# Last attention, end of a quarter: fifth tile's copies ahead of the sines, transposes ahead of the cosines, running mean ahead of the first features

## The diff under test

The change alters the order of events, and puts two pieces of work under other events. On ACT the copies of the fifth tile's features (k = 4) now come ahead of the sines. The transposes of quarter p+2 (PE and ACT) come ahead of the cosines. On DVE the running mean of quarter p+2 comes ahead of the first chunk of quarter p+1. The exponential of the widths stays under "widths". The residual on DVE now follows the additions of "hidden" instead of the running mean, for all four quarters, so also for the first two, whose preparation stands ahead of the loop.

```diff
@@ -346,6 +346,8 @@
             p, k = divmod(x, NJ)
             if x < NT:
                 events.append(("features", x))
+            if p + 1 < NP and k == 4:
+                events.append(("sines", p + 1))
             if x < NT and k in (0, 2):
                 events.append(("chunk", 3 * p + 1 + k // 2))
             if 1 <= x <= NT:
@@ -354,11 +356,12 @@
                 events.append(("retrieved", x - 2))
             if p + 1 < NP:
                 events += [[("hidden", p + 1)], [("tokens", p + 1, 0)], [("tokens", p + 1, 1)],
-                           [("widths", p + 1), ("sines", p + 1)], [("weights", p + 1), ("cosines", p + 1)],
-                           [("chunk", 3 * p + 3)]][k]
+                           [("widths", p + 1)], [("weights", p + 1)], []][k]
             if p + 2 < NP:
                 events.append([("gathered", p + 2), ("centre", 1, p + 2), ("variance", 1, p + 2),
                                ("normalize", 1, p + 2), ("transpose", 1, p + 2), ("mean", p + 2)][k])
+            if p + 1 < NP:
+                events += [[], [], [], [], [("cosines", p + 1)], [("chunk", 3 * p + 3)]][k]
             for p in range(NP):
                 for n, name in enumerate((("centre", 2), ("variance", 2), ("normalize", 2), ("transpose", 2),
                                           ("product", 0), ("centre", 3), ("variance", 3), ("transpose", 3))):
@@ -1716,9 +1719,8 @@
                     tokens_out(x, event[2])
                     if event[2]:
                         squash(x)
-                elif kind == "widths":
+                elif kind == "sines":
                     window(x)
-                elif kind == "sines":
                     sines(x)
                 elif kind == "cosines":
                     cosines(x)
@@ -2207,9 +2209,9 @@
                     routed(x)
                 elif kind == "mean":
                     running_mean(x)
-                    residual(x)
                 elif kind == "hidden":
                     hop_hidden(x)
+                    residual(x)
                 elif kind == "widths":
                     widths(x)
                 elif kind == "weights":
```

## The program it belongs to

```python
h1, ctx = gelu(cat(x, pp) @ hop_w1 + b), cumsum(x @ kce_w + kce_b, axis=1)
ao = (h1 @ hop_w2 + hop_b2).reshape(B, L, H, P + 1)
center, width = tanh(ao[..., :P]) * PI, sigmoid(ao[..., -1:]) * 2 + 0.1
weights = exp(-0.5 * deltas ** 2 / (width ** 2 + 1e-6))
oc, os_ = cos(center + deltas * 0.1), sin(center + deltas * 0.1)
...                                   # mem1_cos, mem1_sin: running sums over the tokens
storage_in = cat(x, ctx / pos)        # ctx / pos: the running mean
st_ph = tanh(gelu(storage_in @ ksk_w1 + ksk_b1) @ ksk_w2 + ksk_b2) * PI
key_ph = tanh(x @ cpe_w + cpe_b) * PI
...                                   # sines and cosines of st_ph and key_ph, gated sums
out = x + (layernorm(mh_out + kv_ret) @ out_w + out_b)
```

## The kernel as it stood

| what | value |
|---|---|
| time, median of 3 runs | 1290.22 us (1290.09 to 1290.66) |
| the profiled execution: its own time, its span | 1287.64 us, 1285.9 us |
| busy over the span: PE, DVE, ACT, POOL | 92%, 60%, 50%, 41% |
| 960 to 980 us: PE, DVE, ACT busy of 20 | 2.37, 15.07, 13.48 |
| 980 to 1000 us | 20.00, 19.12, 14.19 |
| 1020 to 1040 us | 15.63, 19.55, 11.06 |
| 1040 to 1060 us | 20.00, 18.91, 13.97 |
| 1060 to 1080 us | 14.09, 18.24, 16.63 |
| 1080 to 1100 us | 19.70, 17.73, 10.52 |
| 1100 to 1120 us | 17.42, 14.86, 17.77 |

### One profiled run, no edit

How to read it: one execution, slowest core, us unless ns; L and a number is a source line. 1 busy time by engine, 2 the same in 40 slices (tenths; PEclk the granted TensorE clock), 3 DMA queues, 4 the chain that set the end, 5 groups by cost and what they waited for, 6 DMA issues and landing times.

```text
span 1285.9 us, 27645 instructions
## 1 busy us (share of the span) xinstructions
PE 1184.1 (92%) x10479; PEld 765.3 (60%) x10479; DVE 768.2 (60%) x1651; ACT 639.7 (50%) x1453; POOL 523.1 (41%) x1114
## 2 busy tenths in 40 slices
PE   7999999999999999999999999499865798878897
PEld 6665665666666666666666666354443576766443
DVE  5565555655556656566565564225359898896553
ACT  1336556556555554554554555124037766844554
POOL 3111444754545545644555545231876212412100
PEclk9989999999999999999999999799986786868999
DMA  4100000000000000000000000111111000000001
GB/s 88 18 5 2 2 2 2 4 6 2 4 2 2 3 2 3 2 2 2 3 2 2 3 2 3 33 66 68 19 17 11 3 1 1 10 8 2 13 13 24
DMA packets 34753, 14.69 MB, mean 11 GB/s; under 512 B 31412, under 2 KB 32020, under 8 KB 34623
## 3 DMA queue, kind: packets, MB, share of 16 engines
q1 hardware_dynamic: 30015, 11.02, 3.8%
q0 software_dynamic: 4608, 1.91, 1.6%
HBM read 6.53 MB, written 7.27 MB: 11 GB/s over the span
## 4 chain that ended last, share of the span: by engine, by line
PE 73%; DVE 12%; POOL 5%; issue 5%; ACT 3%; DMA 1%; SPq 0%; POOLq 0%; DVEq 0%; ACTq 0%
PE psum L765 21%; PE psum L746 10%; PE psum L671 9%; PE psum L737 8%; PE psum L721 4%; POOL XN L1356 3%; PE psum L656 2%; DVE arena L2071 2%; PE psum L1013 1%; PE psum L1061 1%; PE psum L1037 1%; PE psum L564 1%; PE psum L577 1%; PE psum L821 1%; PE psum L834 1%
## 5 line engine op out<-in xcount | busy, mean ns | idle before, releaser
L1487 ACT ACTIVATE arena<-psum 125x500 f32<-125x500 f32 x576 | 306.9, 585 | 329.6 <-PE psum L746 329.6
L1873 DVE TENSOR_REDUCE arena<-psum 125x1 f32<-125x500 f32 x384 | 242.6, 674 | 184.6 <-PE psum L671 184.5
L671 PE MATMUL psum<-arena 32*125 32x500 f32 (+1 forms) x1536 | 321.9, 515 | 0.3 <-DVE arena L1860 0.3
L765 PE MATMUL psum<-arena,XN 125*64 125x250 f32 x2304 | 307.1, 387 | 0.2 <-ACT arena L1487 0.2
L746 PE MATMUL psum<-arena 32*125 32x250 f32 x2304 | 290.0, 368 | 0.0
L746 PEld LDWEIGHTS psum<-arena 32*125 32x125 f32 x2304 | 213.6, 182 | 11.2 <-issue 0.5
L765 PEld LDWEIGHTS psum<-arena,XN 125*64 125x64 f32 x2304 | 140.0, 136 | 120.8 <-issue 78.0
L1876 DVE TENSOR_REDUCE arena<-psum 125x2 f32<-125x500 f32 x192 | 121.4, 674 | 68.9 <-PE psum L671 64.8
L671 PEld LDWEIGHTS psum<-arena 32*125 32x125 f32 x1536 | 127.0, 182 | 3.5 <-issue 1.0
L737 PE MATMUL psum<-arena,onesb 3*125 3x500 bf16 x576 | 122.2, 421 | 0.0
L1279 POOL TENSOR_SCALAR arena<-arena 125x4 bf16<-125x4 f32 x96 | 22.2, 231 | 192.7 <-DVE arena L1881 191.0
(11 more groups left out here) (369 smaller groups left out, 1873.6 us busy)
## 6 DMA issues: line engine op xcount, KB each, us to landing
arena<-arena SPq DMA_DIRECT2D x192, 1.5 KB
expert_in<-XN SPq DMA_DIRECT2D x8, 256.0 KB, 4.8
arena<-expert_in SPq DMA_DIRECT2D x4, 512.0 KB, 5.2
expert_out<-arena SPq DMA_DIRECT2D x4, 512.0 KB, 2.6
out<-H SPq DMA_DIRECT2D x16, 93.8 KB
expert_in<-XN,slot_in POOLq DMA_INDIRECT x48
XN<-expert_out,slot_out POOLq DMA_INDIRECT x48
arena<-in_L_ffn_w SPq DMA_DIRECT2D x2, 256.0 KB
```

The costliest lines, as they stand in the source:

```text
L671: last = pe.matmul(ps[0:R, at_:at_ + hi - lo], QH[row:row + 32, b, g, j * R:(j + 1) * R], KH[row:row + 32, b, g, lo:hi], start=True, stop= ...
L765: last = pe.matmul(ctx_bank[64 * h2:64 * h2 + 64, 0:THIRD], XN[:, p, c, a, :], PR[:, x % 4, h2, i * THIRD:(i + 1) * THIRD], start=(c == 0) ...
L1487: act.activation(PR[:, x % 4, h2, :], st_bank[(2 * x + h2) % 3][0:R, 0:2 * THIRD], ACT.Exp)\
L1873: dve.reduce_max(MX[:, q % 2, 0, 2 * h2 + tile:2 * h2 + tile + 1], ps[0:R, 0:2 * THIRD], AX)\
```

## Expected

The prediction took DVE as the bound where the change acts, with PE waiting for it. Its terms 1.9 + 2.1 + 1.1 summed to +5.1 us, 1295.3; less 0.8 it forecast 1294.5 us, range 1289.8 to 1297.5.

## On the chip

The kernel now needs 0.59% more time.

| | before | changed |
|---|---|---|
| time, median of 20 executions | 1290.01 us | 1297.86 us |
| ratio of changed to before | | 1.0059, 95% interval 1.0045 to 1.0073 |
| the profiled execution: its own time, its span | 1287.64, 1285.9 us | 1292.6, 1290.8 us |
| a second trace, taken later: its own time, its span | 1287.11, 1285.4 us | 1297.23, 1295.4 us |

The change costs 0.59%, 7.6 us of 1290. Executions of the changed kernel lie between 1289.3 and 1302.4 us (one far slower execution of each kernel, 1336.9 us before and 1519.4 us changed, is left aside), and the first profiled one is among the faster, so its trace shows 4.9 us of loss only; a second trace of it shows 9.5 us and is needed for the rest.

What follows compares the result with a forecast made beforehand.

Steps and rivals of the forecast that it cites:

- the way to the other side: PE idles less before the sines, keeps its clock, delivers hidden's second product early; DVE gains 1.7 and 0.7, loses 1.9: 1289.7 us.
- The residual's 1.9 us ahead of the first tiles: Second quarter's residual leaves DVE's slack before the first chunk and lands behind hidden's additions near 987 us: +1.9 us.
- The first passage, +2.1 us: Near 1038 us: DVE's additions of hidden end at 1038.7 instead of 1038.5, as PE sets them, residual on top: +2.1 us.
- The second passage, +1.1 us: First chunk 1.9 us later, PE's products with it; the product DVE awaits at 1089.86 us slips about 1 us: +1.1 us.
- The third passage, 0: At the third passage ACT's chain is as long as before: 0.
- The 0.8 us taken off: Subtracted from the summed 1295.3 us for waits further on that can absorb some of the loss, giving 1294.5 us.

## Review

### Why the prediction was wrong

The forecast was slower, by 4.3 us (1294.5 us, 1289.8 to 1297.5). The chip gave 1297.86 us, a ratio of 1.0059 (1.0045 to 1.0073), 7.6 us of loss.

**The main cause** is the place of the residual, two additions of 0.95 and 0.96 us on DVE, behind both additions of "hidden". Moved alone it costs 5.4 us (ratio 1.0042, 1.0026 to 1.0057); put back alone it takes 4.7 us off the changed kernel's median. At the passages it now stands behind a wait for PE's second product of "hidden". In the traces that wait follows from what DVE still has to do between the first chunk and the additions: none before, 1.24 us with the residual alone taken out of there, 1.87 us with the running mean alone taken out, 3.79 us with both. Ahead of the first tiles the residual leaves a slack and delays the masks by about 1.2 us. Medians and traces do not give the same size: between two traces in which the clock was low equally long the residual is worth 2.0 us (203.40 against 205.44 us from the first chunk to tile 23's mask).

**Here is the step that failed**: TensorE's clock has no term in the sum; it stands only in the way to the other side, as a clock that is kept. Every term takes PE's products at the speed of the traced execution of before, and the change is priced as DVE's time and waits alone. In the changed kernel the granted clock fell to the half level at the wait for tile 1's masks, and in the traced execution near the median (1297.23 us) it stayed there for about 17 us. From tile 1's mask to tile 6's, where the sum had +2.1 us, that execution lost 6.6 us; the one in which the clock was back within 4 us lost 3.0. In the execution near the median PE's products for "hidden", which the sum had 0.7 us later, came 5.2 us later, counted from tile 1's mask.

**The residual's 1.9 us ahead of the first tiles.** The reading was right: the first chunk still waits for the cosines (DVE's idle time before it grew from 0.57 to 2.43 us), and the work comes back where DVE has no slack. As DVE time it measured 1.15 us (30.89 against 29.74 us from the first chunk to tile 1's mask), or 1.55 against the changed kernel with the residual of the first two quarters put back. That kernel takes 1291.24 us, though, 6.1 us less than the 1297.36 us beside it, three times the term.

What the residual has to do with the clock is only in part shown. In all three traces with it moved PE waited 2.08 or 2.09 us for tile 1's masks, and the clock fell. In the five traces with the residual of the first two quarters in its old place the wait was 1.35 or 1.36 us three times, without a fall, and 1.97 us twice, with one, of which one lasted about 17 us. So the fall comes without the residual's move as well. The five traces with a fall share something else: after PE's idle time of 16.1 us ahead of the first tiles the clock rose 3.4 to 5.2 us behind PE's first product, against 5.8 to 6.3 us in the three without, and a PE that is sooner at full speed waits longer for the masks. How long the clock stays low sets the size: between the masks of tiles 1 and 4 the changed kernel took 14.28 us with the short fall and 18.31 us with the long one, and the kernel with copies and transposes alone, which had no fall, 13.28. That the residual makes the long fall more frequent, and so costs 6.1 us, is a reading of the spread of the executions; no run took the clock's part away by itself.

The Trainium skill, page "TensorE: Matmul & The Clock Gate", section "Part 1: The HAM clock gate", says that the time at which the clock changes depends on the phase of a free-running monitor, so that the same kernel differs from one execution to the next. The two traces of the changed kernel agree: equal instructions, equal waits of 2.09 us for the masks, and a clock that is low for less than 4 us in the one and for about 17 us in the other. This page of the Trainium skill puts the variation of the transition at 0.5 us either way; here the clock rose anywhere from 3.4 to 6.3 us behind PE's first product ahead of the tiles, and the measurement decides.

**The first passage, +2.1 us.** The mechanism is in the trace: the fifth tile's wait of 2.14 us is gone, the cosines come later, and the residual follows a second addition that PE sets, behind 3.79 us of idle time. From tile 1's mask to tile 6's the changed kernel took 43.89 us against 40.90, so +3.0 us in the trace with the short fall, and +6.6 us in the other. The prediction had the cosines, and the first chunk behind them, 0.75 us later and PE's products for "hidden" 0.7 us later. Counted from tile 1's mask, which leaves out the delay ahead of it, the chunk came 1.7 us later in the trace with the short fall (18.52 us against 16.80) and 5.3 us later in the other (22.07), and the products 1.6 and 5.2 us later (35.17 and 38.75 against 33.54). Where the clock did not fall, with copies and transposes alone, the chunk came 0.2 us later (17.00). So the +2.1 us was too small by what the clock cost on the way to the first chunk.

**The second passage, +1.1 us.** Tiles 6 to 12 took 49.03 us against 47.55: +1.5 us. The product that DVE awaited at 1089.86 us came at 1094.60, 4.7 us late, and 3.3 of them were there at tile 6's mask already. **The third passage, 0.** Tiles 12 to 23 took 77.97 us against 77.74: +0.2 us, as forecast.

**The 0.8 us taken off** for waits that might absorb some of the loss: nothing absorbed it. The spans differ by 4.9 us, and tile 23's mask is already 4.97 us late.

**The way to the other side** had PE idle less before the sines and keep its clock. With copies and transposes alone PE does idle less there, and the clock stays full longer, to 1018.6 us against 1012.9; it gains 2.2 us up to tile 4's mask. Then PE idles 6.92 us ahead of the first chunk, where it idled 4.37 us before, and the gain is gone: that kernel is at 1.0010 of before (0.9995 to 1.0024).

**The rest of the change** is not free either. With the residual in its old place 3.1 us of loss remain (1.0024, 1.0010 to 1.0037). Putting the running mean back too leaves 1.3 us (1.0010, 0.9995 to 1.0024), which may be nothing. The mean ahead of the chunk makes the chunk and PE's products later: from tile 10's mask to tile 12's the kernel took 25.64 us with it and 23.63 without.

### What to carry to other kernels

Work that already lies in a slack is free only there; before moving it, look at what its new neighbours wait for, since an operation in a strictly ordered list placed behind a wait inherits the whole wait. Work that stands between a request and its answer also hides the wait for it: taking 1.9 and 2.6 us of work out of there brought a wait of 3.79 us. Allow for TensorE's clock in the range of a forecast: here two executions with the same instructions and the same wait of 2.09 us differed by 4.0 us in one stretch. And where the executions of a kernel spread by more than the effect looked for, take a trace of a typical one before explaining the median, and compare stretches in which the clock did the same.

### What the runs showed of the hardware

The granted clock fell at waits of 1.97 to 2.09 us for tile 1's masks in five traces of five, and not at waits of 1.35 to 1.36 us in three of three, at the same place of the program. The length of one wait does not decide it alone: later in the same traces, at tile 4's mask step, the clock fell 1.2 us behind the end of a PE wait of 1.32 us in two of them (the changed kernel's first trace, and the one with the first two residuals back). The time that it then stayed low differed between executions with identical instructions, from within 4 us to about 17 us. Behind an idle time of 16.1 us PE worked for 3.4 to 6.3 us before the clock rose. At the low level eight products of the mask step took 1.21 us instead of 0.71.

The Trainium skill, page "TensorE: Matmul & The Clock Gate", section "Architectural detail: the array is 16× 32×32, not 1× 128×128", describes DVE and ACT as strict first-in, first-out. The trace agrees: the residual at 1039.85 us needs nothing of the product that DVE awaited until 1039.39, and started only behind it.
